# A graph-network kernel of four layers: the first layer prepares a fifth stored block of S per chunk and splits its row sums over PSUM and GpSimd

## The edit

The first layer now also prepares S for block 4 of each chunk, with one cut and one refinement on VectorE, four passes on ScalarE and a store from ScalarE's queue; the last layer prepares three blocks per chunk and loads five. The row sums are split: ScalarE copies block 0 into `rowacc`, which now lies in PSUM banks 4 to 7, VectorE adds blocks 1, 4, 6 and 7, GpSimd adds blocks 2, 3 and 5 in `total` in SBUF, and folds the sum into `rows`. ScalarE takes over the normalising passes from VectorE. The degree products move from before the next chunk's block 0 to after its block 1, and the order of blocks in chunk 0 of the last layer changes. Core of the diff (loops of the before that it replaces are cut):

```diff
-FRESH = (0, 2, 4, 6)
-STORED = (1, 3, 5, 7)
+FRESH = (0, 2, 6)
+STORED = (1, 3, 5, 7, 4)
+EARLY = 4
...
-    return STORED[:3] + FRESH + STORED[3:] if c == 0 else tuple(range(NBLK))
+    return (1, 3, 5, 4, 0, 2, 6, 7) if c == 0 else tuple(range(NBLK))
...
-        rowacc = work[:, 0:BW]
+        total = work[:, BW:2 * BW]
...
+        rowacc = ps[:, 4:8, :].rearrange("p a q -> p (a q)")
+        kr_e, ky_e = kr[:, KEPT - 1, :], ky[:, KEPT - 1, :]
...
+            def summed(c, b):
+
+                if b in (2, 3, 5):
+                    sp.wait_ge(l0_sum_g, 2 * c + (2 if b == 5 else 1))
+                elif b == 0:
+                    sp.wait_ge(l0_copied, c + 1)
+                else:
+                    sp.wait_ge(l0_sum, 4 * c + {1: 1, 4: 2, 6: 3, 7: 4}[b])
+                if b == EARLY:
+                    sp.wait_ge(e_cut, c + 1)
+
+            for k in range(RING, NCH * NBLK + RING):
+                sp.wait_ge(l0_mult, k - RING + 1)
+                summed((k - RING) // NBLK, (k - RING) % NBLK)
+                load(adjT, k // NBLK % NCH, k % NBLK)
...
+            sp.wait_ge(e_out, 16 * NCH)
             sp.wait_ge(l2_mult, NCH * NT - 2)
             load_s(0, 1)
             load_s(0, 5)
+            load_s(0, 4)
...
+            for c in range(NCH):
+                block_loaded(pool, 0, c, 2)
+                block_loaded(pool, 0, c, 3)
+                if c > 0:
+                    pool.wait_ge(l0_fold, c)
+                add(total, flat(2), flat(3), ALU.add).then_inc(l0_sum_g, 1)
+                block_loaded(pool, 0, c, 5)
+                pool.wait_ge(l0_sum_g, 2 * c + 1)
+                add(total, total, flat(1), ALU.add).then_inc(l0_sum_g, 1)
+                pool.wait_ge(l0_sum, 4 * (c + 1))
+                add(total[:, 0:2 * CH], total[:, 0:2 * CH], total[:, 2 * CH:4 * CH], ALU.add).then_inc(l0_half, 1)
+                pool.wait_ge(l0_half, c + 1)
+                if c > 0:
+                    pool.wait_ge(l0_deg, c)
+                add(rows[:, :], total[:, 0:CH], total[:, CH:2 * CH], ALU.add).then_inc(l0_fold, 1)
...
-                    if tail and b == 0:
-                        l0_degree(c - 1)
...
+                    if tail and b == 1:
+                        l0_degree(c - 1)
...
-                        l0_degree(NCH - 1)
                         pe.wait_ge(l0_norm, NCH - 1)
+                        pe.wait_ge(l0_acc_taken, NCH)
...
+                    if first and b == 1:
+                        l0_degree(NCH - 1)
...
+            def l0_copy(c):
+
+                block_loaded(act, 0, c, 0)
+                if c > 0:
+                    act.wait_ge(l0_sum, 4 * c)
+                fn(rowacc, ring[:, 0, :, :].rearrange("p t q -> p (t q)"), ACT.Copy).then_inc(l0_copied, 1)
+
+            l0_copy(0)
...
-                fn(agg[:, :], bank[0], ACT.Copy, scale=bc[:, R_AL:R_AL + 1]).then_inc(l0_acc_taken, 1)
+                fn(bank[3], bank[0], ACT.Copy, scale=bc[:, R_AL:R_AL + 1]).then_inc(l0_acc_taken, 1)
+
+            def l0_rstd_seed(c):
+                act.wait_ge(l0_var, c + 1)
+                o.step(fn(lg[:, :], l0_ve, ACT.Ln))
+                o.settle()
+                o.step(fn(y0[:, :], lg[:, :], ACT.Exp, scale=-0.5))
+                o.settle()
+                fn(n1[:, :], y0[:, :], ACT.Square).then_inc(l0_seed, 1)
+
+            def l0_normalise(c):
+                act.wait_ge(l0_rstd, c + 1)
+                for t in range(TPC):
+                    last = fn(xb[:, c * CH + t * P:c * CH + (t + 1) * P], pre[:, t * P:(t + 1) * P], ACT.Identity,
+                              scale=rs[:, t:t + 1], bias=nm[:, t:t + 1])
+                last.then_inc(l0_norm, 1)
+
+            def early_seed(c):
+                act.wait_ge(e_cut, c + 1)
+                if c > 0:
+                    act.wait_ge(e_out, 16 * c)
+                o.step(fn(ky_e, kr_e, ACT.Ln, bias=tinyc))
+                o.settle()
+                fn(ky_e, ky_e, ACT.Exp, scale=-1.0).then_inc(e_seed, 1)
+
+            def early_sense(c):
+                act.wait_ge(e_inv, c + 1)
+                o.step(fn(ky_e, ky_e, ACT.Square, bias=rmu))
+                o.settle()
+                fn(ky_e, ky_e, ACT.Exp, scale=nk).then_inc(e_s, 1)
+
+            def early_store(c):
+                act.wait_ge(e_s, c + 1)
+                act.dma_start(s_dram[c * NS + STORED.index(EARLY)], ky_e).then_inc(e_out, 16)
             def l0_keep_xt(c):
                 act.wait_ge(l0_tr, c + 1)
                 fn(xt[:, chunk(c)], bank[3], ACT.Copy).then_inc(l0_xt_kept, 1)
-            l0_take(0, first=True)
-            rstd_seed(0, l0_var, l0_seed)
-            l0_keep_xt(0)
-            with act.Fori(1, NCH - 1) as c:
-                o.enter(c, 1, 1)
-                l0_take(c)
-                rstd_seed(c, l0_var, l0_seed)
-                l0_keep_xt(c)
-            o.leave(NCH - 2)
+            early_seed(0)
+            for c in range(1, NCH):
+                l0_take(c - 1, first=c == 1)
+                l0_copy(c)
+                early_sense(c - 1)
+                l0_rstd_seed(c - 1)
+                early_store(c - 1)
+                l0_normalise(c - 1)
+                l0_keep_xt(c - 1)
+                early_seed(c)
...
+            early_sense(NCH - 1)
+            early_store(NCH - 1)
+            l0_rstd_seed(NCH - 1)
+            l0_normalise(NCH - 1)
...
+                for t in range(TPC):
+                    step(v.bn_stats(st[:, t, :], pre[:, t * P:(t + 1) * P]))
+                o.settle()
+                for t in range(TPC):
+                    step(v.bn_aggr(l0_mv[:, t, :], st[:, t, :]))
+                o.settle()
+                v.tensor_scalar(l0_ve, l0_mv[:, :, 1], EPS, None, ALU.add).then_inc(l0_var, 1)
+
+            def l0_scale(c):
+                dve.wait_ge(l0_seed, c + 1)
+                then(v.scalar_tensor_tensor(out=l0_n2, in0=n1[:, :], scalar=-0.5, in1=l0_ve,
+                                            op0=ALU.mult, op1=ALU.mult))
+                then(v.scalar_tensor_tensor(out=rs[:, :], in0=l0_n2, scalar=1.5, in1=y0[:, :],
+                                            op0=ALU.add, op1=ALU.mult))
+                v.scalar_tensor_tensor(out=nm[:, :], in0=l0_mv[:, :, 0], scalar=-1.0, in1=rs[:, :],
+                                       op0=ALU.mult, op1=ALU.mult).then_inc(l0_rstd, 1)
+
+            def l0_add(c, b, k):
+
+                block_loaded(dve, 0, c, b)
+                if k == 1:
+                    dve.wait_ge(l0_copied, c + 1)
+                else:
+                    dve.wait_ge(l0_sum, 4 * c + k - 1)
+                to = total if b == NBLK - 1 else rowacc
+                v.tensor_tensor(to, rowacc, ring[:, b % RING, :, :].rearrange("p t q -> p (t q)"), ALU.add)\
+                    .then_inc(l0_sum, 1)
+
+            def l0_add_pool(c):
+
+                dve.wait_ge(l0_sum_g, 2 * (c + 1))
+                dve.wait_ge(l0_sum, 4 * c + 3)
+                v.tensor_tensor(rowacc, rowacc, total, ALU.add).then_inc(l0_added, 1)
+                dve.wait_ge(l0_added, c + 1)
+
+            def early_cut(c):
+
+                a = ring[:, EARLY % RING, :, :].rearrange("p t q -> p (t q)")
+                v.scalar_tensor_tensor(out=kr_e, in0=a, scalar=CUTOFF, in1=a, op0=ALU.is_lt, op1=ALU.mult)\
+                    .then_inc(e_cut, 1)
+
+            def early_refine(c):
+                dve.wait_ge(e_seed, c + 1)
+                then(v.tensor_tensor(kr_e, kr_e, ky_e, ALU.mult))
+                v.scalar_tensor_tensor(out=ky_e, in0=kr_e, scalar=2.0, in1=ky_e, op0=ALU.subtract, op1=ALU.mult)\
+                    .then_inc(e_inv, 1)
+
+            for c in range(NCH):
+                if c > 0:
+                    l0_mix(c - 1)
+                l0_add(c, 1, 1)
+                if c == 1:
+                    for i in range(RING):
+                        dve.wait_ge(s_xa[i], 16)
+                if c > 0:
+                    early_refine(c - 1)
+                    l0_residual(c - 1)
+                l0_add(c, 4, 2)
+                if c == 0:
+                    setup()
+                    dve.wait_ge(s_xt, 16)
+                if c == 1:
+                    dve.wait_ge(s_xt_rest, 16)
+                early_cut(c)
+                if c > 0:
+                    l0_scale(c - 1)
+                l0_add(c, 6, 3)
+                l0_add_pool(c)
+                l0_add(c, 7, 4)
```

More of the change, by code:

```diff
@@ L179, in gnn_layers_kernel @@
         bank = [ps[:, i, :] for i in range(8)]
+        rowacc = ps[:, 4:8, :].rearrange("p a q -> p (a q)")
+        kr_e, ky_e = kr[:, KEPT - 1, :], ky[:, KEPT - 1, :]
+        l0_mv = bank[2][:, 64:64 + 2 * TPC].rearrange("p (t k) -> p t k", t=TPC)
+        l0_ve, l0_n2, l0_d = (bank[2][:, 80 + i * TPC:80 + (i + 1) * TPC] for i in range(3))
         l2_mv = bank[6][:, 0:2 * TPC].rearrange("p (t k) -> p t k", t=TPC)
@@ L193, in acc @@
         def acc(c):
-            return bank[0] if c % 2 else bank[7]
+            return bank[7] if c % 2 else bank[0]
```

(59 more changed lines are left out.)

## What the kernel has to compute

```python
x = layernorm(x + L0(x, adj))   # A' = a*adj + (1-a)*I; relu(((A' @ x) / rowsum(A')) @ W.T + b)
x = layernorm(x + L1(x, adj))   # relu(adj @ x @ W.T + b), then a GRU cell
x = layernorm(x + L2(x, adj))   # graph attention, four heads
x = layernorm(x + L3(x, adj))   # S @ (x @ W + B), S as below

mask = (adj < 0.5) & ~eye(4096)
r = where(mask, adj, 1.0)
S = where(mask, exp(-(1/r - 1/mu)**2 / (2*sigma**2)), 0.0)
```

## Where the time went without the edit

| | us |
|---|---|
| time, median of 3 runs | 1625.0 (1622.76 to 1625.08) |
| the profiled execution: its own time | 1625.9 |
| its span in the trace | 1623.9 |
| TensorE (PE) busy | 1516.1 (93%) |
| VectorE (DVE) busy | 1476.6 (91%) |
| ScalarE (ACT) busy | 1011.6 (62%) |
| GpSimd (POOL) busy | 781.2 (48%) |

### One profiled run, no edit

How to read it: one execution, slowest core, us unless ns; L and a number is a source line. 1 busy time by engine, 2 the same in 40 slices (tenths; PEclk the granted TensorE clock), 3 DMA queues, 4 the chain that set the end, 5 groups by cost and what they waited for, 6 DMA issues and landing times.

```text
span 1623.9 us, 23691 instructions
## 1 busy us (share of the span) xinstructions
PE 1516.1 (93%) x8438; PEld 573.6 (35%) x8438; DVE 1476.6 (91%) x2104; ACT 1011.6 (62%) x1232; POOL 781.2 (48%) x271
## 2 busy tenths in 40 slices
PE   8999999899899869999999999999999997899887
PEld 3444444344444322232323323232322223333333
DVE  5888888899999879899999999999999997999996
ACT  0000005999999955565565565656565558999995
POOL 0000000111111149999999999999999980000000
PEclk9999999999999979999999999999999998999999
DMA  9777778888888712232222222222222245577661
GB/s 383 262 282 283 282 282 285 325 330 333 329 327 322 299 42 102 79 105 79 104 79 104 82 102 82 101 79 105 79 105 78 105 147 228 222 266 271 266 265 46
DMA packets 43862, 310.27 MB, mean 191 GB/s; under 512 B 4993, under 2 KB 4994, under 8 KB 6658
## 3 DMA queue, kind: packets, MB, share of 16 engines
q1 hardware_dynamic: 39026, 273.91, 45.3%
q10 hardware_dynamic: 4752, 35.13, 5.5%
HBM read 273.37 MB, written 35.65 MB: 190 GB/s over the span
## 4 chain that ended last, share of the span: by engine, by line
PE 58%; ACT 19%; DVE 15%; issue 6%; DMA 1%; POOL 0%; DVEq 0%; ACTq 0%; SPq 0%
PE ps L421 14%; PE ps L631 12%; PE ps L588 11%; PE ps L601 11%; DVE work L1336 4%; ACT work L980 3%; ACT work L765 3%; ACT work L972 3%; ACT work L974 3%; PE ps L678 2%; ACT work L769 2%; PE ps L471 2%; DVE work L1209 2%; ACT work L982 2%; DVE work L1204 1%
## 5 line engine op out<-in xcount | busy, mean ns | idle before, releaser
L387 POOL TENSOR_TENSOR work<-work,ring 128x1536 f32<-128x1536 f32 (+1 forms) x256 | 742.0, 3038 | 11.4 <-DVE work L1336 11.4
L1336 DVE SCALAR_TENSOR_TENSOR work<-ps,wn,ring 128x512 f32<-128x512 f32 x1024 | 678.4, 742 | 17.5 <-ACT ps L883 14.7
L375 POOL TENSOR_TENSOR xa<-stage,bc 128x512 f32 x8 | 38.4, 4801 | 541.8 <-DVE stage L1095 541.8
L588 PE MATMUL ps<-work,en 128*1 128x512 f32 x1024 | 265.2, 594 | 8.0 <-DVE work L1336 8.0
L631 PE MATMUL ps<-work,gat 128*32 128x512 f32 x1280 | 265.5, 593 | 5.6 <-POOL work L387 5.4
L601 PE MATMUL ps<-work,gat 128*32 128x512 f32 x512 | 262.4, 594 | 6.2 <-ACT work L930 6.2
L678 PE MATMUL ps<-work,xt 128*128 128x512 f32 x512 | 234.6, 612 | 34.6 <-ACT work L982 34.6
L590 PE MATMUL ps<-work,wd_m 128*3 128x512 f32 x512 | 262.4, 594 | 0.0
L589 PE MATMUL ps<-work,wd_h 128*2 128x512 f32 x512 | 262.3, 594 | 0.0
L613 PE MATMUL ps<-ring,wd_a 128*3 128x512 f32 x512 | 262.3, 594 | 0.0
L631 PE MATMUL ps<-work,wp 128*32 128x512 f32 x512 | 261.8, 593 | 0.0
(11 more groups left out here) (204 smaller groups left out, 2631.9 us busy)
## 6 DMA issues: line engine op xcount, KB each, us to landing
ring<-in_adjT_dram SPq DMA_DIRECT2D x160, 1024.0 KB, 5.2
ring<-in_adj_dram SPq DMA_DIRECT2D x64, 1024.0 KB, 4.8
s_kept<-work ACTq DMA_DIRECT2D x32, 1024.0 KB, 5.7
work<-s_kept SPq DMA_DIRECT2D x32, 1024.0 KB, 4.8
out_dram<-stage SPq DMA_DIRECT2D x8, 256.0 KB, 5.5
xt<-in_x_T_dram ACTq DMA_DIRECT2D x1, 1536.0 KB, 9.1
xa<-in_x_nat_dram SPq DMA_DIRECT2D x1, 1024.0 KB, 12.9
wp<-in_wpack_dram SPq DMA_DIRECT2D x1, 704.0 KB, 15.5
```

The source lines that it names most:

```text
L387: nc.gpsimd.tensor_tensor(tau2[:, nt % NTAU, 0:k, :], tau[:, nt % NTAU, 0:k, :], a.unsqueeze(1).broadcast_to([P, k, CH]), ALU.mult).then_i ...
L588: mm(bank[5][h * FO:h * FO + 1, :], en[:, nt, h:h + 1], tau[:, slot, h, :], **flags)
L1336: v.scalar_tensor_tensor(out=tau[:, nt % NTAU, h, :], in0=bank[h], scalar=wn[:, nt, h:h + 1], in1=a, op1=ALU.mult, op0=ALU.is_lt if h == M ...
```

## Expected

It took TensorE to bound the first layer and, after the change, TensorE's matmuls the last: 27 gained less 7, 15 and 3 leaves 2 us; with a little for chunk 0 finishing earlier, 1622.0 us, range 1607.0 to 1638.0.

## Measured

New time over old: 1.0172, so slower.

The changed kernel takes 1653.55 us (median of 4 runs, 1650.13 to 1654.97), beside 1625.04 us of the kernel before measured with it: a ratio of 1.0172, 95% interval 1.016 to 1.0184. It is slower by 28.5 us.

The account below looks back on a forecast made before the run.

Parts of the forecast that it names:

- a gain of 27 us in the last layer: Last layer: with three fresh blocks instead of four, seven chunks each gain 3.9 us, 27 us in all.
- a loss of about 25 in the first: Mainly first layer: 7 us for bare takes, 15 for transposition waits, 3 for second-layer seam and chunk 0 set-up.
- GpSimd's adds should fit within the chunk: First layer: GpSimd's row-sum adds were expected to fit within each chunk; no cost was given for them.
- the end of the refinement: First layer, VectorE: counted from the end of the take, refinement was to end at 9.0 us.
- TensorE's wait before the transposition of the normalised rows: First layer: rows ready 20.9 us after the take, transposition weights loaded at 18.8; wait 2.1 us, seven times, 15 us.
- The take: First layer: degree products no longer run while ScalarE takes the accumulator; about 0.9 us for each of eight chunks, 7 us.
- 28.2 us of matmuls as the new limit: Last layer: TensorE's own matmuls, some 28.2 us per chunk with the transposition, become the limit.
- the waits of chunk 0: Last layer: chunk 0's waits, behind the tail of the third layer, were to largely stay.
- The set-up in chunk 0 and the seam to the second layer: ScalarE's extra work at the seam to the second layer and the set-up in chunk 0: an estimated 3 us together.
- The strongest other way in the forecast: VectorE and GpSimd hold each other up, transposition waits 4 us not 2, time 1638 us; no separate chance given.

## Looking back

### Why the prediction was wrong

The forecast was a gain of 27 us in the last layer against a loss of about 25 in the first: 1622 us, between 1607 and 1638. Measured were 1653.55.

The main cause of the slowdown: in the first layer GpSimd's row-sum adds and VectorE's passes with two operands in SBUF shut each other out. VectorE's second refinement pass takes 6.48 us instead of 2.29 in six of the seven chunks behind the first, and all that follows it, up to the normalised rows that TensorE transposes, comes 3.9 us later than without the collision; TensorE then idles 4.7 us, its granted clock is 0.50 behind the wait, and the matmuls of the next three blocks take 12.16 us instead of 10.46. With GpSimd's adds held back until these passes were over, and nothing else changed, the pass took 2.29 us, the wait was 0.84 us, the clock stayed up, and the kernel took 1617.22 us, 36.3 less.

1. "GpSimd's adds should fit within the chunk" is the step that failed. They do fit by length (4.5 us twice, 2.35 and 1.26 in a chunk of 30), but they were priced as if the engines were independent. The forecast put the end of the refinement 9.0 us after the take (ScalarE's reading of the finished chunk out of PSUM); it came at 12.9 us (159.20 to 172.10), and with the adds kept apart at 8.7. The trace of before had a sign: GpSimd's one add in each chunk of the second layer, 128x512, took 5.3 us in seven chunks of eight, and 1.3 us in the one where VectorE ran no such passes beside it:

```profile
318.73 5.29 POOL L375 TENSOR_TENSOR xa<-stage,bc 128x512 f32 x1 [317.11 <-DVE stage L1095]
...
318.38 2.29 DVE L1204 SCALAR_TENSOR_TENSOR work<-ring 128x2048 f32<-128x2048 f32 x1
320.58 2.29 DVE L1209 TENSOR_TENSOR work<-work 128x2048 f32<-128x2048 f32 x1
322.90 3.27 DVE L1210 SCALAR_TENSOR_TENSOR work<-work 128x2048 f32<-128x2048 f32 x1
```

The add stood through two passes, 4.0 us, and then held up the third, which took 3.27 us instead of 2.29.

The Trainium skill, on its page "SBUF — State Buffer", section "SBUF: two separate sides", calls the pair of ports that the two engines share "an exclusive lock, not a bandwidth split": a VectorE operation with two SBUF inputs against a GpSimd operation that reads SBUF, and the first to start has it for its whole instruction. The traces agree, with 6.48 against 2.29 us for the pass that began second, and 5.92 against 4.5 for the add when the pass began first.

2. TensorE's wait before the transposition of the normalised rows was put at 2.1 us and measured 4.7; without the collision it was 0.84. So the count of VectorE's and ScalarE's own durations was good to about 1 us, and on the safe side. That the loss runs through this wait, and not through GpSimd's or VectorE's load, was shown by moving the transposition behind block 6: the pass still took 6.48 us, the wait was gone, and the kernel took 1615.09 us.

3. The clock was left out of the sum. A wait was priced at its own length; here 4.7 us of idle time brought another 1.7 us of slow matmuls in each chunk. With useless products in the wait the kernel took 1642.65 us, 10.9 less, with the rows as late as before. A wait of 0.84 us brought no fall: the matmuls behind it took 10.46 us.

   The Trainium skill, "TensorE: Matmul & The Clock Gate", section "What's actually happening", has this as a gate that is at half rate when the engine idles and is released by activity; the granted 0.50 behind the wait agrees.

4. The take, which TensorE now waits out because the degree products no longer run beside it, was forecast at 0.9 us per chunk and measured 0.84: right. With 4.7 of wait, 0.84 of take and 1.70 of clock, 7.2 of the 7.5 us by which a chunk grew (37.36, against 29.90 before, from VectorE's copy of block 0 at 131.01 to the next at 160.91) are named.

5. The gain in the last layer, forecast at 27 us, is 28.7 between the two traces and 29.2 with the last layer's change alone on the kernel before (1596.01 us). That the total came out is luck, two misses of opposite sign. The forecast had it from seven chunks at 3.9 us, with 28.2 us of matmuls as the new limit, and let the waits of chunk 0 largely stay. But a chunk takes 29.3 us (ScalarE's take at 1614.00 and at 1643.32): TensorE still waits 1.1 us in it for ScalarE, which first makes the take and then the next fresh block's S. So the seven chunks gained 18.1 us together, and chunk 0 gained 10.6.

6. The set-up in chunk 0 and the seam to the second layer were put at 3 us together; the first chunk lost 2.6 us and the second and third layers 2.7. Of the 2.7, 2.2 are at the seam: TensorE's wait for the second layer's first take is 3.3 us, and was 1.1. In the set-up a 32x128 pass of VectorE took 4.05 us beside a GpSimd add, where it took 0.28 before; what share of the 2.6 that is was not measured.

7. The strongest other way in the forecast named the right mechanism, VectorE and GpSimd holding each other up, with a wait of 4 us and 1638 us. It was set too low, because it had neither the clock nor a measured size for the hold: 4.2 us, nearly the whole of GpSimd's instruction of 4.5. With the wait at 4.7 us instead of 2.1 and 1.7 us for the clock, seven times each, the forecast's own sum moves from 1622 to 1652.

### What to carry to other kernels

Separate queues do not make work on GpSimd independent of VectorE: find the VectorE instructions with two SBUF operands that it can meet, price each meeting for VectorE at up to GpSimd's whole instruction (4.2 of 4.5 us here) and for GpSimd at one VectorE pass or more (4.0 us here, two passes), and keep the two apart with a semaphore or with a sum in PSUM. Price a wait of TensorE together with the slow matmuls behind it, and look first whether the consumer of the late rows can come later: moving the transposition by two blocks was worth as much here (1615.09 us) as taking the collision away (1617.22), and with either the changed kernel is faster than the kernel before, by 10.1 and 8.0 us.

### What the runs showed of the hardware

- A GpSimd add that is waiting gets in between two VectorE passes that follow each other within 0.03 us (163.31 + 2.28, then 165.62): the second pass waited 4.2 us. It did not get in where the next pass starts before the one ahead has ended: in the second layer of the kernel before, the add at 318.73 stood through the passes of 318.38 to 320.67 and 320.58 to 322.87, and went ahead of the one at 322.90. So the hold can last longer than one VectorE instruction.
- VectorE's adds with one operand in PSUM were not held: with the two kept apart, one ran its 2.30 us (from 131.63) wholly inside a GpSimd add (129.85 to 134.38).
- Two operands are not needed for a hold: a 32x128 pass of VectorE's set-up, one tensor in SBUF times a column, took 4.05 us (from 26.94) beside a GpSimd add (26.41 to 30.92), and 0.28 us the next time.
- TensorE's granted clock was at 0.50 behind an idle stretch of 4.7 us and stayed at full rate behind those of 0.84 us and, with the transposition two blocks later, 1.73 us; the slow stretch cost 1.7 us.
